# Which pairs of B have their last convolution tap made by ScalarE and GpSimd: even instead of odd

### What does this kernel compute?

```python
zxbcdt = u @ in_proj_w.T
xBC = causal_conv1d(xBC, conv_w, conv_b)      # four taps along the tokens
Bm = xBC[..., D_INNER:D_INNER + N_HEADS * D_STATE].reshape(b, l, N_HEADS, D_STATE)
Cm = xBC[..., D_INNER + N_HEADS * D_STATE:].reshape(b, l, N_HEADS, D_STATE)
...
cb = jnp.einsum('bcihn,bcjhn->bcijh', Cr, Br)
scores = jnp.where(mask[None, None, :, :, None], seg * cb, 0.0)
y_intra = jnp.einsum('bcijh,bcjhp->bcihp', scores, xr)
```

### Which lines change?

The list of pairs for which ScalarE makes the product of B's last tap and GpSimd adds it becomes 2, 4, ..., 14 (seven pairs) instead of 3, 5, ..., 13 (six). For the odd pairs VectorE makes all three remaining taps of B. C is treated as before.

```diff
-        shared_taps = list(range(3, PAIRS - 1, 2))
+        shared_taps = list(range(2, PAIRS - 1, 2))
```

### What does the profiler show before the change?

How to read it: one execution, slowest core, us unless ns; L and a number is a source line. 1 busy time by engine, 2 the same in 40 slices (tenths; PEclk the granted TensorE clock), 3 DMA queues, 4 the chain that set the end, 5 groups by cost and what they waited for, 6 DMA issues and landing times.

```text
span 1130.4 us, 21206 instructions
## 1 busy us (share of the span) xinstructions
PE 1009.0 (89%) x7808; PEld 615.7 (54%) x7808; DVE 788.5 (70%) x1763; ACT 545.1 (48%) x1154; POOL 388.3 (34%) x601
## 2 busy tenths in 40 slices
PE   6999797899999998999999998999998999988667
PEld 3445545554454666654454656654444657656442
DVE  4889635678889664778889654778889555677435
ACT  3888520246888311346888311346887320341312
POOL 3467200132666010132666010132566000131652
PEclk9999998799999899999999999999999999998878
DMA  6899300003444000003444000003444703105468
GB/s 209 309 297 309 101 1 19 1 2 97 136 132 145 2 0 19 20 2 97 138 132 143 1 1 19 19 2 97 141 140 144 195 0 83 49 1 149 147 215 308
DMA packets 74743, 113.64 MB, mean 101 GB/s; under 512 B 6167, under 2 KB 64670, under 8 KB 73744
## 3 DMA queue, kind: packets, MB, share of 16 engines
q1 hardware_dynamic: 71952, 104.48, 29.4%
q0 software_dynamic: 1536, 3.60, 1.0%
q10 hardware_dynamic: 1152, 4.19, 0.9%
HBM read 93.46 MB, written 19.40 MB: 100 GB/s over the span
## 4 chain that ended last, share of the span: by engine, by line
PE 52%; DVE 22%; ACT 11%; issue 8%; POOL 4%; DMA 2%; SPq 0%; DVEq 0%; POOLq 0%; ACTq 0%
PE bank L957 19%; DVE hf L1825 8%; PE bank L1033 4%; DVE turned_p L2085 4%; PE bank L1280 3%; PE bank L1238 3%; ACT hf L1487 2%; PE bank L970 2%; PE bank L1324 2%; PE bank L1327 2%; PE bank L1048 2%; POOL rs L1651 2%; ACT dec L1542 2%; PE bank L948 2%; PE bank L1379 1%
## 5 line engine op out<-in xcount | busy, mean ns | idle before, releaser
L957 PE MATMUL bank<-uT,w_in 128*128 128x512 f32 (+1 forms) x584 | 272.2, 607 | 15.7 <-DVE hf L1825 12.9
L1825 DVE SCALAR_TENSOR_TENSOR hf<-bank,conv_w,hf 128x510 f32<-128x510 f32 (+2 forms) x232 | 169.4, 744 | 35.2 <-ACT yg L1496 27.8
L957 PEld LDWEIGHTS bank<-uT,w_in 128*128 128x128 f32 (+1 forms) x584 | 102.4, 188 | 134.3 <-issue 87.0
L1651 POOL TENSOR_TENSOR rs<-ve,half 128x2 f32<-128x2 f32 x56 | 39.0, 697 | 294.7 <-DVE ve L1969 294.5
L1487 ACT ACTIVATE hf<-bank,conv_b,conv_w 128x512 f32<-128x512 f32 x128 | 98.7, 771 | 61.7 <-PE bank L957 61.7
L1124 PE MATMUL bank<-hf 64*64 64x128 f32 (+3 forms) x2048 | 88.7, 306 | 12.8 <-issue 8.0
L957 PE MATMUL bank<-uT,w_gu 128*128 128x512 f32 x224 | 99.0, 593 | 0.0
L1124 PEld LDWEIGHTS bank<-hf 64*64 64x64 f32 x2048 | 74.7, 134 | 42.7 <-issue 30.4
L1465 ACT ACTIVATE xc<-bank 128x512 f32<-128x512 f32 x44 | 26.3, 597 | 118.5 <-PE bank L957 77.1
L2266 DVE TENSOR_REDUCE nmax<-bank 128x2 f32<-128x256 f32 (+1 forms) x128 | 65.4, 552 | 20.3 <-PE bank L1327 18.1
L1714 POOL TENSOR_TENSOR hf<-hf,yg 128x506 f32<-128x506 f32 x52 | 65.9, 1267 | 23.8 <-DVE hf L1839 17.2
(11 more groups left out here) (343 smaller groups left out, 2130.9 us busy)
## 6 DMA issues: line engine op xcount, KB each, us to landing
hf<-cum_dram SPq DMA_DIRECT2D x32, 384.0 KB, 3.6
dec<-cum_dram SPq DMA_DIRECT2D x32, 384.0 KB, 3.6
tmp<-cum_dram SPq DMA_DIRECT2D x32, 384.0 KB, 3.7
x<-cum_dram SPq DMA_DIRECT2D x32, 384.0 KB, 3.7
y_dram<-xf SPq DMA_DIRECT2D x16, 512.0 KB, 6.2
w_in<-in_w_in SPq DMA_DIRECT2D x1, 3584.0 KB, 11.5
w_in<-in_w_egu SPq DMA_DIRECT2D x6, 512.0 KB, 9.2
w_in<-y_dram ACTq DMA_DIRECT2D x5, 512.0 KB, 10.9
```

Of the source, the lines that this page charges most:

```text
L957: mm = pe.matmul(plan[key][0:n, :], w[:, k, cols], uT[:, k, :], start=k == 0, stop=k == DC - 1)
L1651: pool.tensor_tensor(rs[:, cols], ve[:, cols], half[:, cols], ALU.pow).then_inc(rstd_ready.sem, 1)
L1825: ins = dve.scalar_tensor_tensor(d, x, conv_w[:, j, TAPS - 1 - s:TAPS - s], d, ALU.mult, ALU.add)
```

### What were the times without the change?

| what | value |
|---|---|
| median of 3 runs | 1131.7 us (1131.4 to 1133.87) |
| the profiled execution's own time | 1132.17 us |
| its span | 1130.4 us |
| TensorE matmul busy | 1009.0 us, 89% |
| VectorE busy | 788.5 us, 70% |
| ScalarE busy | 545.1 us, 48% |
| GpSimd busy | 388.3 us, 34% |
| chain that ended last, by engine | PE 52%, DVE 22%, ACT 11%, issue 8%, POOL 4% |
| its two largest lines | PE L957 (projections) 19%, DVE L1825 (taps) 8% |

### What was expected?

The prediction took a two-pair ring in the scan, through ScalarE's unbroken run and C's taps, as the bound. 6 x 0.65 + 0.2 = 4.1 us a round, 16 us in four, 1131.7 + 16 = 1148; predicted 1147 us, range 1139 to 1153.

### What happened to the run time?

Run time went up by 0.74%.

| | before | changed |
|---|---|---|
| median | 1131.55 us (1130.36 to 1133.87, 8 runs) | 1140.33 us (1138.29 to 1141.89, 8 runs) |
| ratio to before | | 1.0074, 95% interval 1.006 to 1.0087 |
| span of the profiled execution | 1130.4 us | 1139.4 us |
| VectorE busy | 788.5 us | 781.6 us |
| ScalarE busy | 545.1 us | 547.7 us |

The kernel became slower by 8.8 us, 0.7%. VectorE has less work and ScalarE only 2.6 us more, so no engine's total explains it; the order of the work does.

What follows compares the result with a forecast made beforehand.

Steps and rivals of the forecast that it cites:

- the ring: Scan, steady two-pair period: B projection, ScalarE's unbroken run, VectorE's taps of C, C projection; period predicted from 11.64 to 12.3 us.
- the odd products freed nothing: Odd half of the scan: TensorE is its own limit, so taking away the 0.68 us odd product should free nothing.
- The other side: If the way to C has unseen slack, the 0.24 us B wait goes 28 times, 7 us: 1125 us; faster 0.08.
- The sum: Seven even pairs a round: 6 x 0.65 + 0.2 = 4.1 us, 16 us in four rounds.
- The cost of one product: ScalarE's even product, between B's first tap and the decays: 0.68 us long, counted as 0.65 us lost per pair.
- Pair 2: First even pair of a round's scan: not singled out, so among the six counted at 0.65 us lost each.
- The period in which VectorE also makes a gated output: The even pair beside VectorE's gated output should lose only about 0.2 us a round.

### Why was the prediction right, and where its sizes were off?

**The main cause.** The change put a ScalarE product for B's last tap, for the even pairs, between B's first tap and the decays (the exponentials that ScalarE makes for the scores). ScalarE works there without a break up to its product for C, VectorE's two taps of C wait for that product, and TensorE's next C projection waits for those taps, as they read the bank that it writes. This chain closes every two pairs, from one projection of B for an even pair to the next; it is called the ring here, and its length, the period, went from 11.64 to 12.21 us. With ScalarE's even product left out of the changed kernel (which then lacks B's last tap for the even pairs) the period was 11.64 us again and the kernel took 1126.98 us instead of 1140.33 us; with the products for all pairs from 2 to 14 it was 12.21 us and the kernel took 1140.45 us. VectorE's wait for the new product is not the way: in the changed kernel VectorE is done with B's taps and idle for 1.08 us before ScalarE's product for C lets it go on.

**The direction and the ring: right.** The prediction said that this run of ScalarE sets the period, that the added product goes wholly into it, and that the period becomes 12.3 us; it is 12.21 us. It said slower, 1147 us within 1139 to 1153; measured were 1140.33 us, 1.3 us above the low end. (Its terms add up to 1148 us, and it gives no reason for the 1 us less.)

**That the odd products freed nothing: right in the steady part.** The prediction said that the products of the odd pairs were worth nothing, as TensorE set the time there. Without any product of B's last tap the steady period stayed at 11.64 us and the kernel took 1134.22 us, 2.4 us more than before (ratio 1.0033). A part of that is the one period in a round in which VectorE also makes a gated output: 12.44 to 12.78 us in rounds 1 to 3 against 12.26 to 12.27 us. How much of the rest belongs to the taps is open, as the granted clock of those executions was lower as well, 0.965 against 0.969.

**The other side, a gain down to 1125 us through the 0.24 us that TensorE waited before the odd pair's B projection: it did not come, and the runs show why.** The wait is gone in the changed kernel, but even with the product left out as well the period didn't fall below 11.64 us. The ring goes over C's bank: TensorE began B's projection sooner and then waited 0.17 us for C's, which started 7.04 us after the even B projection, as it had before the change. A wait that one sees is not a gain if another path of the same ring ends as late.

**The sum: 4.1 us a round were forecast, for seven even pairs, and 2.5 us measured (round 3's scan).** Three terms were mis-sized:

- The cost of one product was put at 0.65 us; its recorded duration is 0.68 us. What it takes in a run of ScalarE without a break is the time to the start of the next instruction: 325.48 - 324.91 = 0.57 us. Five such stretches a round, the four steady periods and the end, cost 5 x 0.57 = 2.85 us instead of 3.25 us. The Trainium skill, page "ScalarE: Activation LUTs", section "What ACT_TABLE_LOAD costs", says that back-to-back activations overlap by about 93 ns; the trace agrees in kind, with 0.68 - 0.57 = 0.11 us.
- Pair 2 was counted as a cost like the others. It is a gain of 0.29 us: at the start of a round the projection of B for pair 3 waited 1.35 us for the third VectorE tap, and the product shortens that wait (to 0.57 us, with the product for pair 2 added to the kernel before) by more than C then loses. The step that failed is taking one period in the middle as a picture of the first; the error is 0.94 us a round, the largest of the three.
- The period in which VectorE also makes a gated output was put at +0.2 us and gave -0.06 us: it lasted 12.27 us before, so it was already longer than the 12.21 us that the ring with the product takes.

0.40 + 0.94 + 0.26 = 1.6 us a round, which is 4.1 - 2.5. In four rounds the scans lost 10.8 us by the traces, and 1.8 us came back outside, 1.68 us of it in a stretch behind one scan where the granted clock was 1.00 instead of 0.88 for 14 us. The dip came behind none, one or both of two such scans in the traces of other kernels, and the granted clock differs between executions of one kernel too, so the change can't be credited with it. The medians over eight executions differ by 8.8 us as well and not by the 10.8 us of the scans; with clocks alike on average (0.970 in ten executions of the changed kernel, 0.969 in 22 of the one before) it stays open what makes up those 2 us there. The three terms were all too large, and the stated range was wide enough for that.

The Trainium skill, page "Perfetto Trace Analysis", section "Optimization Strategy", says that the same gap, repeated over a stretch on the engine that should be saturated, can mean too few buffers for the next tile. The trace fits: 0.63 us before each C projection of an odd pair, for the single bank that C of every pair from 2 on uses. That a second bank would remove it was not tried.

### What carries over to other kernels?

Before moving a helper's work from one half of a loop to another, follow the ring: from the start of one projection, over every engine, to the next start of the same kind. ScalarE was busy for 48% of the span only, and yet the added product cost its full 0.57 us in each steady period, as the run it joined is unbroken and lies on the ring; the products taken away elsewhere gave nothing back there. Price an added instruction by the start-to-start distance of its neighbours, not by its recorded duration, and read the first, the last and any odd period by themselves; they can have the other sign.

### What did the runs show that was not expected?

With TensorE's visible wait of 0.24 us gone and no product of B's last tap on ScalarE at all, the steady period was 11.64 us to a hundredth, the same as three other arrangements of the taps had: with products for the odd pairs, for none, and for the odd ones and pair 2. The chain over C's taps sets it: C's projection started 7.04 us after the even B projection with the product left out, and TensorE has no pause in the 4.60 us behind it.

The dip of the granted clock to a mean of 0.88 over the 14 us behind a scan costs about 1.7 us and is there in some traces and not in others: behind the scans of rounds 1 and 2 it stood in both cases before and with the products for all pairs, in one case with the change, and in neither with no products. In that last trace a dip fell into the end of round 2's scan instead, whose last stretch took 19.71 us where it takes 18.66 us at full clock. The dip is a fifth of the whole effect studied here, so the spans of two single profiles are a poor measure of that effect; the periods are a good one.
